# Two float32r parts instead of three bfloat16 parts for the scores, and the layer norm applies moved from VectorE to ScalarE

**Trace summary.** How to read it: one execution, slowest core, us unless ns; L and a number is a source line. 1 busy time by engine, 2 the same in 40 slices (tenths; PEclk the granted TensorE clock), 3 DMA queues, 4 the chain that set the end, 5 groups by cost and what they waited for, 6 DMA issues and landing times. The chain is left out here.

```text
span 316.6 us, 9468 instructions
## 1 busy us (share of the span) xinstructions
PE 250.8 (79%) x3565; PEld 180.7 (57%) x3565; DVE 277.5 (88%) x736; ACT 237.4 (75%) x426; POOL 230.3 (73%) x451
## 2 busy tenths in 40 slices
PE   5667677788888888888888888888888888986653
PEld 5556565556665556555556655556655556654332
DVE  4167848999999999999999999999999999988751
ACT  2247488998888888888888888888888998874230
POOL 3846757888888888888888888888888888566331
PEclk9799799999999999999999999999999999999785
DMA  5992000000000000000000000000000000000000
GB/s 137 316 340 77 3 2 1 2 2 3 2 20 0 20 3 19 0 19 2 21 0 19 2 21 2 18 1 17 6 2 19 0 19 3 20 18 2 17 18 17
DMA packets 11581, 9.55 MB, mean 30 GB/s; under 512 B 720, under 2 KB 10768, under 8 KB 11536
## 3 DMA queue, kind: packets, MB, share of 16 engines
q1 hardware_dynamic: 11536, 8.95, 9.5%
HBM read 6.85 MB, written 2.10 MB: 28 GB/s over the span
## 5 line engine op out<-in xcount | busy, mean ns | idle before, releaser
L391 ACT ACTIVATE q_rows<-rows_ps 128x1024 bf16<-128x1024 bf16 x32 | 32.8, 1024 | 42.0 <-PE rows_ps L709 42.0
L718 PE MATMUL s_ps<-k_rows,q_rows 51*128 51x128 bf16 x512 | 25.6, 220 | 32.5 <-DVE neg_max L670 32.5
L709 PE MATMUL rows_ps<-ident_b,q_split 128*128 128x128 bf16 x512 | 40.1, 222 | 8.9 <-POOL q_split L379 3.5
L709 PEld LDWEIGHTS rows_ps<-ident_b,q_split 128*128 128x128 bf16 x512 | 30.0, 99 | 26.4 <-DVE q_split L613 14.6
L323 POOL TENSOR_TENSOR g_scaled<-g_in,g_inv 128x480 f32<-128x480 f32 x34 | 34.2, 1005 | 12.2 <-DVE g_inv L529 9.3
L670 DVE TENSOR_REDUCE neg_max<-s_ps 128x8 f32<-128x1024 f32 x32 | 38.7, 1210 | 4.5 <-PE s_ps L718 4.5
L364 POOL TENSOR_TENSOR gq<-g_grid,g_scale 128x480 f32<-128x480 bf16 x34 | 34.0, 1001 | 8.1 <-DVE g_grid L537 8.1
L718 PEld LDWEIGHTS s_ps<-k_rows,q_rows 51*128 51x128 bf16 x512 | 14.5, 94 | 43.1 <-DVE neg_max L670 39.6
L565 DVE TENSOR_REDUCE neg_max<-s_ps 128x8 f32<-128x1024 f32 x32 | 38.9, 1215 | 0.2 <-PE s_ps L718 0.2
L391 ACT ACTIVATE k_rows<-rows_ps 128x1024 bf16<-128x1024 bf16 x32 | 32.8, 1025 | 3.6 <-PE rows_ps L709 3.6
L727 PE MATMUL o_ps<-probs,v_pad 128*32 128x128 f32 x1024 | 34.6, 276 | 0.4 <-ACT probs L403 0.4
(11 more groups left out here) (96 smaller groups left out, 656.5 us busy)
## 6 DMA issues: line engine op xcount, KB each, us to landing
kv_all<-in_ctx_dram SPq DMA_DIRECT2D x1, 3072.0 KB, 19.8
out_dram<-x_all SPq DMA_DIRECT2D x16, 128.0 KB, 1.8
kv_all<-in_ctx_dram SPq DMA_DIRECT2D x1, 768.0 KB, 7.3
x_all<-in_x_dram SPq DMA_DIRECT2D x1, 384.0 KB, 5.1
kv_all<-in_ctx_dram SPq DMA_DIRECT2D x1, 256.0 KB, 3.6
w_raw<-in_L_ffn_w_down_dram SPq DMA_DIRECT2D x1, 176.0 KB, 4.4
x_all<-in_x_dram SPq DMA_DIRECT2D x1, 128.0 KB, 2.3
w_raw<-in_L_ffn_w_gate_dram SPq DMA_DIRECT2D x1, 128.0 KB, 3.3
```

Of the source, the lines that this page charges most:

```text
L391: return nc.scalar.activation(o, i, ACT.Copy)
L709: last = nc.tensor.transpose(rows_ps[:, i, :], src[:, 2 * i:2 * i + 2].rearrange("p h s d -> p (h s d)"), ident_b[:, :])
L718: last = nc.tensor.matmul(dst[:, e, i, :], rows_l[at, c * PC + i, :], rows_r[at, c * PC + i, :], start=True, stop=True)
```

**Timings so far.**

| what | before |
|---|---|
| time, median of 3 runs | 318.33 us (318.26 to 320.92) |
| the profiled execution: time, span | 318.53 us, 316.6 us |
| busy share of the span: VectorE, TensorE, ScalarE, GpSimd | 88%, 79%, 75%, 73% |
| mean granted TensorE clock | 0.967 |
| negated row maximum of 8 heads, 128x1024 float32 (VectorE) | 1.21 us, twice a step |
| GpSimd operation on 128x128, 128x2, 128x1 float32 | 0.43, 0.45, 0.23 us |
| eight bfloat16 transposes of 128x128, together | 0.62 us |
| four float32 transposes of 128x128, together | 0.66 us |
| six float32 matmul passes of 128x128 (`w_down`), together | 0.89 us |
| ScalarE wait for the queries to be turned, 80 to 250 us | 22.3 us in 21 steps |

**Reference program.**

```python
# x (32, 128, 128), ctx (32, 128, 256), seq_len (32, 1); 16 heads of 8; FFN width 352; all float32
def xattn(memory, query, b, seq_len):
    k_mem, v_mem = split(memory, 2, axis=2)
    Q = split_heads(query, 16) * 8 ** -0.5
    logits = einsum('bhqd,bhkd->bhqk', Q, split_heads(k_mem, 16)) + b
    logits = logits + -1e12 * (1.0 - valid)          # keys at or past seq_len
    return merge_heads(softmax(logits) @ split_heads(v_mem, 16))

def fp4_linear(x, w):       # blocks of 16: scale = max|.| / 6, values rounded to the FP4 grid
    return einsum('bsk,nk->bsn', fp4_quant_dequant(x), fp4_quant_dequant(w))

def ffn(x, w_gate, w_up, w_down):
    return fp4_linear(silu(fp4_linear(x, w_gate)) * fp4_linear(x, w_up), w_down)

x = x + xattn(ctx, layernorm(x), b, seq_len)
x = x + ffn(layernorm(x), w_gate, w_up, w_down)
```

**Patch.** The scores and the transposed scores use two float32r parts (high, and the rest) instead of three bfloat16 parts: three products, with bias and maximum parts as further rows, contracted over 26 or 28 rows. A head takes 4 slots of 8 float32 columns instead of 8 slots of bfloat16, so that four heads fit in one turned tile: a turn is four float32 transposes of 128x128 instead of eight bfloat16 ones, and the copy of a turned tile is 128x512 float32 instead of 128x1024 bfloat16. Heads are placed in four groups of 32 rows instead of two of 64, with v and the attention output reordered to match. The maximum is split in two parts (two VectorE operations) instead of three (four). GpSimd makes the rest of keys in one operation instead of three, and the parts of queries in two instead of four. Both layer norm applies are ScalarE operations, out = slope * x + shift, at the end of the ScalarE step; GpSimd makes slope (128x2x2) and shift (128x2) after the power.

```diff
--- before.py
+++ after.py
...
-    SLOTS = 8
-    HW = SLOTS * DH
-    ROWS_SCORES = 6 * DH + 3
-    ROWS_PROBS = 6 * DH + 6
-    PAIRS = H // 2
+    SLOTS = 4
+    ROWS_SCORES = 3 * DH + 2
+    ROWS_PROBS = 3 * DH + 4
...
-        q_split = sb("q_split", [P, 2, H, SLOTS, DH], BF16)
-        k_split = sb("k_split", [P, 2, H, SLOTS, DH], BF16)
-        q_rows = sb("q_rows", [P, 2, PAIRS, P], BF16)
-        k_rows = sb("k_rows", [P, 2, PAIRS, P], BF16)
-        qm_rows = sb("qm_rows", [P, PAIRS, P], BF16)
+        q_split = sb("q_split", [P, 2, H, SLOTS, DH], F32R)
+        k_split = sb("k_split", [P, 2, H, SLOTS, DH], F32R)
+        q_rows = sb("q_rows", [P, 2, PC, P], F32R)
+        k_rows = sb("k_rows", [P, 2, PC, P], F32R)
+        qm_rows = sb("qm_rows", [P, PC, P], F32R)
...
-        rows_ps = ps("rows_ps", [P, PAIRS, P], BF16)
+        rows_ps = ps("rows_ps", [P, PC, P], F32)
...
@@ -330,10 +332,8 @@
                 if here(n):
 
                     wait(pool, k_high, n + 1)
-                    nc.gpsimd.tensor_tensor(k_rest[:, :], kv_all[:, n, 0:U], k_split[:, o, :, 1, :], ALU.subtract).then_inc(k_prep[K_R], 1)
-                if here(n):
-                    wait(pool, k_prep[K_R], n + 1)
-                    copy(k_split[:, o, :, 2:5:2, :], times(heads(k_rest[:, :]), 2)).then_inc(k_prep[K_M], 1)
+                    nc.gpsimd.tensor_tensor(k_split[:, o, :, 1, :], heads(kv_all[:, n, 0:U]), k_split[:, o, :, 0, :].bitcast(F32),
+                                            ALU.subtract).then_inc(k_low, 1)
...
@@ -344,18 +344,22 @@
                 if in_norms(n):
 
                     wait(pool, ln_pool[POW_EPS], n + 1)
-                    wait_ends(t, pool, xn_vec, n - LN_LAG)
+                    wait(pool, slope_pool, n)
                     nc.gpsimd.tensor_tensor(ln_pow[:, :], ln_var[:, :], half_neg[:, :].broadcast_to((P, 2)), ALU.pow).then_inc(ln_pool[POW_ROOT], 1)
-                if here(n):
+                if in_norms(n):
 
                     wait(pool, ln_pool[POW_ROOT], n + 1)
-                    wait_ends(t, pool, q_vec, n)
+                    wait(pool, q_act, min(n, B))
+                    wait(pool, xn_act, n - LN_LAG)
+                    wait(pool, shift_pool, n)
                     if n == 0:
-                        pool.wait_ge(mask_vec, 3)
-                    nc.gpsimd.tensor_tensor(ln1_rstd[:, :], ln_pow[:, LN1:LN1 + 1], q_scale[:, n:n + 1], ALU.mult).then_inc(ln1_pool, 1)
-                if here(n):
-                    wait(pool, k_prep[K_M], n + 1)
-                    nc.gpsimd.tensor_tensor(k_split[:, o, :, 0, :], heads(k_rest[:, :]), k_split[:, o, :, 2, :], ALU.subtract).then_inc(k_prep[K_L], 1)
+                        pool.wait_ge(signs_vec, 4)
+                    nc.gpsimd.tensor_tensor(ln_slope[:, :, :], ln_pow[:, :].unsqueeze(1).broadcast_to((P, 2, 2)), ln_signs[:, n],
+                                            ALU.mult).then_inc(slope_pool, 1)
+                if in_norms(n):
...
                     wait(pool, q_prep[Q_H], n + 1)
-                    nc.gpsimd.tensor_tensor(heads(q_rest[:, :]), heads(q_f[:, o, :]), q_split[:, o, :, 0, :], ALU.subtract).then_inc(q_prep[Q_R], 1)
-                if here(n):
-                    wait(pool, q_prep[Q_R], n + 1)
-                    copy(q_split[:, o, :, 3:5, :], times(heads(q_rest[:, :]), 2)).then_inc(q_prep[Q_M], 1)
-                if here(n):
-                    wait(pool, q_prep[Q_M], n + 1)
-                    nc.gpsimd.tensor_tensor(q_split[:, o, :, 5, :], heads(q_rest[:, :]), q_split[:, o, :, 3, :], ALU.subtract).then_inc(q_prep[Q_L], 1)
+                    nc.gpsimd.tensor_tensor(q_split[:, o, :, 2, :], heads(q_f[:, o, :]), q_split[:, o, :, 0, :].bitcast(F32),
+                                            ALU.subtract).then_inc(q_prep[Q_L], 1)
                 if n == 3:
 
...
+                    copy(k_split[:, o, :, 0:3:2, :], kv_all[:, n, 0:U].rearrange("p (h d) -> p h d", d=DH)
+                         .unsqueeze(2).broadcast_to((P, H, 2, DH))).then_inc(k_high, 1)
                 n, o = t - 2, p
                 if here(n):
 
...
 
-                    v = kv_all[:, n, U:2 * U].rearrange("p (m s d) -> p m s d", s=2, d=DH)
-                    copy(v_pad[:, o, 0:H:2, 0:DH], v[:, :, 0, :])
-                    copy(v_pad[:, o, 1:H:2, 16:16 + DH], v[:, :, 1, :]).then_inc(v_laid, 1)
+                    v = kv_all[:, n, U:2 * U].rearrange("p (i e c d) -> p i e c d", e=2, c=CH, d=DH)
+                    copy(v_places(o)[:, :, 0, :, 0:DH], v[:, :, 0])
+                    copy(v_places(o)[:, :, 1, :, 16:16 + DH], v[:, :, 1]).then_inc(v_laid, 1)
...
                     copy(k_rows[:, o], rows_ps[:, :, :]).then_inc(k_kept, 1)
+                n, o = t - 2, p
+                if here(n):
+
+                    wait(act, shift_pool, n + LN_LAG + 1)
+                    wait(act, grid_vec[G_SCALED], n)
+                    wait(act, res_vec[O_RES], n + 1)
+                    if n == 0:
+                        act.wait_ge(vec_const, VEC_CONSTANTS)
+                    nc.scalar.activation(g_in[:, 0:U], x_all[:, n, :], ACT.Identity, bias=ln_shift[:, LN2:LN2 + 1],
+                                         scale=ln_slope[:, 0, LN2:LN2 + 1]).then_inc(xn_act, 1)
+                n, o = t + 2, p
+                if here(n):
+
+                    wait(act, shift_pool, n + 1)
+                    wait(act, q_prep[Q_L], n - 1)
+                    nc.scalar.activation(q_f[:, o, :], x_all[:, n, :], ACT.Identity, bias=ln_shift[:, LN1:LN1 + 1],
+                                         scale=ln_slope[:, 0, LN1:LN1 + 1]).then_inc(q_act, 1)
...
+            dve.wait_ge(mask_vec, 3)
+            nc.vector.memset(ln_signs[:, :, 0, :], 1.0).then_inc(signs_vec, 1)
+            nc.vector.memset(ln_signs[:, :, 1, :], -1.0).then_inc(signs_vec, 1)
+            dve.wait_ge(signs_vec, 2)
+            nc.vector.tensor_copy(ln_signs[:, 0:B, 0, 0], q_scale[:, :]).then_inc(signs_vec, 1)
+            nc.vector.tensor_scalar(ln_signs[:, 0:B, 1, 0], q_scale[:, :], -1.0, None, ALU.mult).then_inc(signs_vec, 1)
...
+                to = q_split[:, o].rearrange("p (i e c) s d -> p c e i (s d)", c=CH, e=2)
+                return to[:, :, :, :, 3 * DH + 2 + k]
 
             def grid(n, k):
                 grid_step(k, g_in[:, :], g_scale[:, :], g_inv[:, :], g_scaled[:, :], g_abs[:, :], g_shifted[:, :],
...
+                    wait(dve, ln1_vec[LN_AGGR], n)
                     nc.vector.bn_stats(ln1_stats[:, :], x_all[:, n, :]).then_inc(ln1_vec[LN_STATS], 1)
...
+                    wait(dve, res_vec[LN2_AGGR], n)
                     nc.vector.bn_stats(ln2_stats[:, :], x_all[:, n, :]).then_inc(res_vec[LN2_STATS], 1)
                 n, o = t, p
                 if here(n):
 
                     wait(dve, max_vec[NM_H], n + 1)
-                    nc.vector.tensor_tensor(nm_rest, nm, part(o, 0), ALU.subtract).then_inc(max_vec[NM_R], 1)
+                    nc.vector.tensor_tensor(part(o, 1), nm, part(o, 0).bitcast(F32), ALU.subtract).then_inc(max_vec[NM_L], 1)
...
+                    wait(dve, ln1_vec[LN_STATS], n + 1)
+                    wait(dve, shift_pool, n)
                     nc.vector.bn_aggr(ln_mv[:, LN1, :], ln1_stats[:, :]).then_inc(ln1_vec[LN_AGGR], 1)
...
-                    wait(dve, max_vec[NM_R], n + 1)
-                    nc.vector.tensor_copy(part(o, 1), nm_rest).then_inc(max_vec[NM_M], 1)
...
+                    wait(dve, res_vec[LN2_STATS], n + 1)
+                    wait(dve, shift_pool, n + LN_LAG)
                     nc.vector.bn_aggr(ln_mv[:, LN2, :], ln2_stats[:, :]).then_inc(res_vec[LN2_AGGR], 1)
...
-                    wait(dve, max_vec[NM_M], n + 1)
-                    nc.vector.tensor_tensor(part(o, 2), nm_rest, part(o, 1), ALU.subtract).then_inc(max_vec[NM_L], 1)
...
-                n, o = t - 2, p
-                if here(n):
-
-                    wait(dve, ln_pool[POW_ROOT], n + LN_LAG + 1)
-                    wait(dve, grid_vec[G_SCALED], n)
-                    if n == 0:
-                        dve.wait_ge(vec_const, VEC_CONSTANTS)
-                    nc.vector.tensor_scalar(g_in[:, 0:U], x_all[:, n, :], ln_mv[:, LN2, 0:1], ln_pow[:, LN2:LN2 + 1], ALU.subtract,
-                                            ALU.mult).then_inc(xn_vec, 1)
...
-                    wait(dve, ln1_pool, n + 1)
-                    wait_ends(t, dve, q_prep[Q_L], n - 1)
-                    nc.vector.tensor_scalar(q_f[:, o, :], x_all[:, n, :], ln_mv[:, LN1, 0:1], ln1_rstd[:, :],
-                                            ALU.subtract, ALU.mult).then_inc(q_vec, 1)
...
-                        wait(dve, xn_vec, n + 1)
+                        wait(dve, xn_act, n + 1)
...
             def turn(src, signal):
 
-                for i in range(PAIRS):
-                    last = nc.tensor.transpose(rows_ps[:, i, :], src[:, 2 * i:2 * i + 2].rearrange("p h s d -> p (h s d)"),
```

(144 more changed lines are left out.)

**Effect.** New time over old: 1.1226, so slower.

The changed kernel takes 359.49 us (356.73 to 367.47) against 319.2 us for the kernel before in the same comparison: ratio 1.1226, 95% interval 1.111 to 1.1343, slower. The profiled execution took 356.73 us with a span of 354.8 us; the mean granted clock was 0.89 (before: 0.967).

A forecast was written before the change was run, and what follows sets the result against it. The prediction took VectorE to bound the kernel at 8.23 us a step. With the loop at 7.6 to 8.0 us, a step of about 7.75 us saves 0.5 us in some 29 steps, 14 us: 304 us (290 to 324).

The forecast's parts named there:

- The bound before: VectorE, busy for 39.83 of 40 us, bounds the kernel; its work falls by about 1.47 us, to 6.75 us a step.
- ScalarE's and GpSimd's balances: Per step, ScalarE gains 0.5 us for two applies and loses 1.2 us on copies; GpSimd does some 1.1 us less.
- The loop: From power through slope, shift, ScalarE's apply, block maximum, inverse and scaled product to the next residual: 7.6 to 8.0 us.
- The rival that the prediction named: On TensorE, float32r groups of eight products take about 1.0 us: 8.6 us a step, about 329 us; slower chance 0.16.
- The contention: The FFN apply on VectorE holds 1.05 us, the query form 0.33 us; mostly contention with GpSimd's wide product beside it.

**Why the prediction was wrong.**

The prediction was 304 us (290 to 324), 5% faster; measured were 359.49 us, 12% slower. The main cause is where ScalarE makes the two layer norm applies: at the end of its step, ahead of an exponential that until then waited for nothing of the kind. With that alone changed in the kernel before it took 346.21 us, 8% more; with the applies behind the exponential the changed kernel took 313.89 instead of 359.49 us, 2% below the kernel before.

1. **The bound before, right.** The prediction had VectorE as the bound and its work falling by 1.47 us, to 6.75 us a step. Before the change it was busy for 39.83 of 40 us. In one step at full clock its busy time fell from 8.20 to 6.87 us, near the forecast. The kernel was no longer bound by it.

2. **ScalarE's and GpSimd's balances, right in sign.** The prediction had ScalarE's work down by 0.7 us a step and GpSimd's by 1.1; in one step at full clock they fell from 7.17 to 6.89 and from 6.72 to 5.25 us. (GpSimd loses four operations on wide tiles and one of 128x1, not five wide ones.) The copies of turned tiles shrank from 1024 to 598 ns, two applies of about 0.49 us came (0.4 us from one start to the next, 0.8 us together, estimated at 0.5), and slope and shift took 0.20 and 0.19 us in the chain, less than the 0.45 us estimated for each. None of these totals bound the step.

3. **The loop, the step that failed.** The prediction put the longest loop at 7.6 to 8.0 us and the step at 7.75. That loop ended at the next residual: it followed the shift through the FFN norm's apply, the block maximum and the scaled product, and mentioned that the applies stand between copies and exponentials without following what waits behind them. The real loop was: shift, both applies (0.9 us), exponential (0.92), weighting by the probabilities (1.08), 1.4 us of TensorE's fixed order until the output is turned, norm, the row maximum that stands between (1.22), statistics, variance and power (0.45 + 0.71), slope, shift. It took 8.86 us at full clock, 0.63 us more than the old step; in about 29 steps that is 18 us, which alone puts the time near 337 us, outside the range. With the applies behind the exponential the same float32r kernel had a step of 7.69 us, close to the predicted 7.75. That is chance: 7.69 us is TensorE's own work, busy for 40.00 of 40 us, and no term of the predicted sum.

4. **The granted clock, not in the sum.** It fell to 1.2 GHz in stretches (mean 0.89, before 0.967), where two steps lasted 12.7 and 12.9 us. TensorE sat idle for 1.1 us a step, waiting for the exponential. When 20 unused matmuls filled that wait, the clock from 80 to 280 us was 1.00 and the time fell by 15.7 us. So of the 40.3 us lost about 18 us come from the longer step at full clock and, by the filled kernel, some 16 us from the low clock; the last 6 us or so are not accounted for. The Trainium skill, "TensorE: Matmul & The Clock Gate", section "What's actually happening", says that the gate sets the clock by how busy the array has recently been; the filled run agrees. What is open is what decides how often the clock falls. The kernel before also waited 1.08 us at one place of each step and kept the full clock from 80 to 280 us. With only the applies moved and three bfloat16 parts kept, TensorE waited even 1.59 us a step and was busy for only 31.44 of 40 us from 120 to 160 us, at a clock of 1.00 there (0.931 over the run). So neither the length of one wait nor the busy share of the profile decides it alone.

5. **The rival that the prediction named, right that TensorE's work grows, wrong in size and not the main cause.** It held that float32r could cost 1.0 us for each group of eight products and so reach a step of 8.6 us and 329 us. Its own terms give more: 85% of 8.23 us and 2.4 us on top are 9.4 us, about 352 us, and that this would have come near the measured time is chance, as groups of 1.0 us at full clock did not come. At full clock a group lasts 0.66 us and takes 0.59 us of TensorE's order (before: 0.40 and 0.33 us). This makes TensorE the bound at 7.69 us a step once the loop is open, and not before: with float32r parts alone, the applies left on VectorE, the kernel took 305.05 us (ratio 0.953). With bfloat16 in place of float32r and the applies still ahead of the exponential it took 354.04 us, so the type is not what made the change slow. It did add to it: with three bfloat16 parts and only the applies moved the kernel took 346.21 us, 13.3 us less than the changed one. Their steps at full clock, 8.77 and 8.86 us, explain 3 us of that; the rest is put down, by subtraction only, to the low clock, where TensorE with float32r was busy for all of a 12.90 us step.

6. **The contention, right as read.** The FFN norm's apply on VectorE lasted 1.13 us beside GpSimd's wide product and 0.56 us in the kernel with float32r parts alone, where the product started 0.53 us before it; both times it ended within 0.1 us of the product's end. The Trainium skill, "SBUF — State Buffer", section "SBUF: two separate sides", describes an exclusive lock on a port pair that GpSimd shares with VectorE in some of its forms, held for a whole instruction by whichever of the two starts first. The ends agree with such a wait. The order of starts does not bear it out: in the kernel before the apply was recorded 0.04 us ahead of the product and still ended 0.09 us after it.

**What to carry to other kernels.**

An operation that moves to an engine with spare time also enters its fixed order: for each operation right behind its new place, ask what waits for that one, and follow it round to the moved operation's own input. If the way closes within one step, no step can be shorter than its sum, whatever the busy shares say; here one place further along the order, behind the exponential instead of ahead of it, was worth 45.6 us. When TensorE starts to wait inside such a loop, look at the granted clock before pricing its work.

**What the runs showed of the hardware that was not expected.**

- More work on TensorE kept the clock up: filling the wait brought it from 0.89 to 0.957 over the whole run. But the busy share alone did not tell the clock from 120 to 160 us. Busy for 40.00 of 40 us (float32r parts, applies on VectorE) TensorE had 1.00, and busy for 34.61 us (two bfloat16 parts, applies ahead of the exponential) it had 0.79; the kernel before had 1.00 with 34.18 us, and with only the applies moved it had 1.00 with 31.44 us.
- Eight float32r products over 26 rows and 128 columns appear as eight records, at 0.66 us together at full clock and 1.11 us at 1.2 GHz. With the applies behind the exponential, four float32 transposes of the turned tiles took 0.59 us of TensorE's order in one place of the step and 0.44 us in two others.
